# Three products of constants in each half phase without expert blocks, on TensorE

### Which function is being tuned?

```python
x = x + attn(ln(x))     # 16 heads of 8; scores l x m, softmax over l,
                        # att = softmax(einsum('blhd,bmhd->blmh', q, k) * scale, axis=2)
                        # out = einsum('blmh,blhd->blhd', att, v): v times a row's sum of att
x = x + ffn(ln(x))      # 8 experts, top 2 of gate logits, relu(x @ w1[e]) @ w2[e], 128 -> 512 -> 128
x = x + scan(ln(x))     # 16 states: two cumulative sums over the 256 tokens, exp and division
x = x + ffn(ln(x))
```

### What does the change do?

A new function `keep_busy` is called twice in every half phase of phases 0 to 17. In a half phase that belongs to a run it does nothing. Elsewhere PE makes products of two constant 128 x 128 matrices (`ones` and `upto`) into `hb[0]`, whose result nobody reads: one ahead of the half phase's sums and scores, two behind them. Behind the first run, it waits for the last copy out of the bank by the run before. Phases 0 to 17 have 288 half phases, 178 of them without a run: 0 to 95, 130 to 159, 198 to 223 and 262 to 287.

```diff
+            def keep_busy(n, half, times):
+
+                k = n * HALVES + half
+                spans = [(p * HALVES + h, p * HALVES + h + halves) for p, h, halves in (RUN_FIRST[run] for run in RUNS)]
+                if any(first <= k < last for first, last in spans):
+                    return
+                over = sum(last <= k for first, last in spans)
+                if over:
+                    pe.wait_ge(*run_dve.at(f"o{NBS[over - 1] - 2 + NBS[over - 1] % 2}", over - 1))
+                for _ in range(times):
+                    pe.matmul(hb[0][:, 0:P], ones[:], upto[:], start=True, stop=True)
+
...
                     run_downs(n, half)
+                    if n < NSEQ + 2:
+                        keep_busy(n, half, 1)
                     if half == 0 and ct is not None:
                         scan_sums(ct, 7)
...
                         attn_score(n, at, round_of(half) + HALVES)
+                    if n < NSEQ + 2:
+                        keep_busy(n, half, 2)
                     run_half(n, half)
```

### Where does the old version spend its time?

One profiled execution on the slowest core, in us unless ns is written; L12 is line 12 of the kernel. 1 busy time (PEld: TensorE's weight loads), 2 busy tenths in 40 slices (PEclk: granted clock), 3 DMA queues, 4 the chain that ended last, 5 costly groups with the idle time before them and its releaser, 6 DMA issues.

```text
span 1393.8 us, 18748 instructions
## 1 busy us (share of the span) xinstructions
PE 1046.8 (75%) x5203; PEld 755.3 (54%) x5203; DVE 887.3 (64%) x2958; ACT 723.5 (52%) x2042; POOL 636.0 (46%) x683
## 2 busy tenths in 40 slices
PE   3787779966999879798875577868886876845663
PEld 2455458744667534476642255656664763735553
DVE  3556656674788888687788876655765577543112
ACT  3777667764777756676754343544544433411110
POOL 3200400043354457553457787644576656655222
PEclk9555569955999865799976699989998997977787
DMA  8100226322333020233302244364535543644373
GB/s 254 49 0 1 85 80 181 120 88 63 99 114 107 29 72 18 69 117 104 113 8 78 69 128 148 112 192 144 175 114 172 179 143 119 182 145 149 110 233 109
DMA packets 105704, 155.79 MB, mean 112 GB/s; under 512 B 10017, under 2 KB 75681, under 8 KB 105473
## 3 DMA queue, kind: packets, MB, share of 16 engines
q1 hardware_dynamic: 92720, 134.31, 31.7%
q0 software_dynamic: 8528, 18.19, 4.3%
q10 hardware_dynamic: 4352, 2.10, 0.5%
HBM read 129.52 MB, written 29.23 MB: 114 GB/s over the span
## 4 chain that ended last, share of the span: by engine, by line
PE 50%; DVE 23%; ACT 9%; issue 7%; POOL 5%; DMA 3%; another core or an unknown queue 3%; SPq 1%; POOLq 0%; DVEq 0%; ACTq 0%
PE h_bank L1364 12%; PE sc_bank L1301 10%; PE h_bank L1373 9%; DVE Pw L954 6%; PE sc_bank L1242 4%; ACT sc_bank L711 4%; DVE rings L965 3%; PE mix_bank L1225 3%; PE prep_bank L1225 3%; DVE nmx_b L899 2%; ACT qk L702 2%; POOL xg L621 2%; PE h_bank L1355 2%; PE prep_bank L1209 2%
## 5 line engine op out<-in xcount | busy, mean ns | idle before, releaser
L573 POOL TENSOR_TENSOR rings<-Rs_b,Abc 128x512 f32<-128x512 f32 x128 | 163.0, 1276 | 280.4 <-DVE Pw L954 266.7
L711 ACT ACTIVATE sc_bank<-sc_bank,nmx_b 128x256 f32<-128x256 f32 x512 | 227.8, 447 | 60.7 <-DVE nmx_b L899 57.7
L1301 PE MATMUL sc_bank<-Pw,upto 128*128 128x512 f32 x256 | 167.7, 742 | 111.7 <-DVE Pw L954 109.8
L776 ACT ACTIVATE hid<-h_bank 128x512 f32<-128x512 f32 x191 | 113.2, 597 | 263.8 <-PE h_bank L1364 248.0
L1364 PE MATMUL h_bank<-xT,wring 128*128 128x128 f32 x1528 | 221.0, 303 | 17.5 <-DVE xT L1081 14.9
L1364 PEld LDWEIGHTS h_bank<-xT,wring 128*128 128x128 f32 x1528 | 204.0, 213 | 41.8 <-DVE xT L1081 24.1
L899 DVE TENSOR_REDUCE nmx_b<-sc_bank 128x2 f32<-128x512 f32 x256 | 173.0, 684 | 64.4 <-PE sc_bank L1242 51.1
L1373 PE MATMUL h_bank<-wring,hid 128*128 128x128 f32 x1528 | 199.8, 285 | 12.1 <-issue 6.1
L1373 PEld LDWEIGHTS h_bank<-wring,hid 128*128 128x128 f32 x1528 | 188.4, 199 | 16.3 <-issue 7.7
L634 POOL DMA_INDIRECT gbuf<-yg,pos x128 | 123.3, 963 | 119.9 <-DMA yg<-eos 58.3
L1090 DVE COPY eos<-h_bank 128x128 f32<-128x128 f32 x191 | 53.3, 288 | 195.3 <-PE h_bank L1373 156.5
(11 more groups left out here) (165 smaller groups left out, 1516.7 us busy)
## 6 DMA issues: line engine op xcount, KB each, us to landing
wring<-wcat SPq DMA_DIRECT2D x191, 512.0 KB
stage<-xg SPq DMA_DIRECT2D x41, 256.0 KB, 5.4
yg<-eos SPq DMA_DIRECT2D x41, 256.0 KB
wcat<-in_w SPq DMA_DIRECT2D x16, 256.0 KB, 5.7
X<-in_x SPq DMA_DIRECT2D x16, 128.0 KB, 5.5
xg<-xnb,pos POOLq DMA_INDIRECT x128
gbuf<-yg,pos POOLq DMA_INDIRECT x128
out<-X ACTq DMA_DIRECT2D x16, 128.0 KB
```

The lines of the kernel that those rows point to most:

```text
L573: pool.tensor_tensor(exp_slot(k).rearrange("p (n d) -> p n d", d=D), Rs[:, c].unsqueeze(1).broadcast_to([P, 4, D]), Abc[:, s].rearrange("p ...
L711: last = act.activation(s[:, c * L:(c + 1) * L], s[:, c * L:(c + 1) * L], ACT.Exp, bias=nmx_b[:, b % 2, c, r:r + 1], accum_out=Z_b[:, b % ...
L776: act.activation(hid[:, b % 2], hb[b % 2][:], ACT.Relu).then_inc(*run_act.done(f"h{b}", r))
L1301: last = pe.matmul(sc[2 + k % 2][:], w[:], v, start=(m == 0), stop=(m == len(products) - 1))
```

### How long did it take before?

| | before |
|---|---|
| median of 3 runs | 1391.96 us (1383.35 to 1396.37) |
| the profiled execution | 1395.55 us, its span 1393.8 us |
| mean granted TensorE clock | 0.796 of full |
| PE busy | 1046.8 us (75%) |
| DVE busy | 887.3 us (64%) |
| ACT busy | 723.5 us (52%) |
| POOL busy | 636.0 us (46%) |
| chain that ended last, by engine | PE 50%, DVE 23%, ACT 9%, issue 7%, POOL 5% |

### What happened to the run time?

Slower: a run takes 2.0% more time than it did.

| | before | after |
|---|---|---|
| median | 1393.12 us, 10 runs (1383.35 to 1396.37) | 1425.58 us, 10 runs (1408.31 to 1455.3) |
| ratio | | 1.0205, 95% interval 1.0164 to 1.0246 |
| profiled execution, its span | 1395.55, 1393.8 us | 1436.87, 1435.1 us |
| mean granted clock in it | 0.796 | 0.865 |
| PE busy | 1046.8 us | 1136.9 us |

The kernel is 2% slower, with a higher granted clock.

A forecast was written before the change was run, and what follows sets the result against it. Stretches without expert blocks were taken as bound by in-order chains through slow half-clock PE products, ACT close behind. Gains of 20, 5, 6 and 1 us, together about 32 us, gave 1,360 us, range 1,325 to 1,395.

The forecast's parts named there:

- The products lift the clock: Stretches without expert blocks: the added products would raise TensorE's granted clock from about 0.50, making its work shorter.
- Sum, if they lift the clock: Adding up the gains of all four stretches on condition that the clock rises: together about 32 us.
- The early stretch gives 0.2 to 0.3 us on 80 half phases, 20 us: First stretch: half phases of 1.9 us become 1.75 with the products, claimed to save 20 us.
- A product costs 0.25 us at full clock, twice that at half: Each added product on PE: about 0.25 us at full clock, 0.75 us per half phase, about twice that at half clock.
- From 275 to 350 us, 5 us less: Stretch granted 0.55: saves 5 us, since the staging of scattered rows does not shorten.
- From 490 to 590 us, 6 us less, from 700 to 800 us 1 us less: Two later stretches: 6 us saved with clock 0.64, PE 81 and DVE 77 of 100; 1 us with DVE 85 of 100.
- The strongest way to the other side: Early half phases stay at 0.50, each 1.1 us longer: near 1,495 us, or 1,427 if a third; slower by over 1%: 0.14.

### Why was the prediction wrong?

The main cause: where the clock stayed at 1.2 GHz or fell to it, three products in each half phase cost more time on TensorE than it had idle. That struck above all in phases 5 and 9, where GpSimd issues the scatters of a group's rows. With the products in these two phases alone the kernel took 1421.71 us, ratio 1.0218, as much as the whole change (1.0205). Phase 5 went from 33.5 to 49.3 us, with PE busy 44.0 of them at a granted clock of 0.50 throughout. Phase 9 went from 39.8 to 52.4 us at a mean clock of 0.66: PE was busy 36.0 us against 24.8, and idle about as long as before (16.4 against 15.0 us).

Phases 3 and 4 add to it when the clock falls there. In the changed kernel's profiled execution, 11 us above the median, it was at 0.50 for 44 of their 77 us, and they lost 15.5 us. With no products in phases 5 and 9 the kernel took 1402.55 us, its executions 1380.26 to 1425.56, the shorter ones at the higher clocks. In the stretches with the scan the raised clock changed nothing.

Point by point:

- *The products lift the clock.* Right in part: in the changed kernel's profile phases 1 and 2 ran at 1.00 where they had been at 0.50, and the mean rose from 0.796 to 0.865. But it was taken to hold over the whole early stretch, and the clock fell again at 111, 186 and 343 us. The step "Sum, if they lift the clock" failed here: its condition was applied to every stretch, also to those where PE stands idle for 11 and 18 us in the midst of the scatters.
- *The early stretch gives 0.2 to 0.3 us on 80 half phases, 20 us.* Mis-sized. The sum's own terms, 1.9 us a half phase before and 1.75 after, differ by 0.15 us, which is 12 us on 80. The terms themselves were near: phases 1 to 4 took 120.2 us before, 1.88 us a half phase, and 113.0 us, 1.77, with the clock at 1.00 all through them, in the profile with no products in phases 5 and 9. That is 0.11 us a half phase, as PE with the products is busy 26.5 of the 27.2 us of a phase. Phase 0, which has less other work, lost 5 us at full clock, so that the first 80 half phases were 2.4 us shorter there, not 20.
- *A product costs 0.25 us at full clock, twice that at half.* Right for products in a row: with eight in each half phase (1519.41 us) each of those beyond three added 0.22 us at full clock, and three added 0.45 us each at half clock ((43.9 - 22.2) / 48, PE's busy time over 16 half phases). With one alone (1426.58 us) it was 0.71.
- *From 275 to 350 us, 5 us less.* Wrong in sign: the 30 half phases 130 to 159 took 81.5 us against 69.0, nearly all of it in phase 9.
- *From 490 to 590 us, 6 us less, from 700 to 800 us 1 us less.* No gain came. With the products there alone the clock rose from 0.61 to 0.87 and from 0.68 to 0.83, and the kernel's ratio was 0.9966 (0.9929 to 1.0003). DVE is busy 74 to 76 us of the 90 to 94 of the first stretch; PE's clock does not set the pace there.
- *The strongest way to the other side* was this one: the products at half clock, 1.1 us more in each half phase, with 1,427 us if it held in a third of the early half phases. The size was right: 16 half phases at 0.50 took 44.7 us against 28.2, 1.03 us more each. The chance of 0.14 was too low, and the place was wrong, as phase 9 lies outside the early stretch. That 1,427 us is so close to the measured 1425.58 is in part luck: the third, 32 half phases, was not worked out from any row, and the 30 of phase 5 and of the stretch measured in phase 9 happen to be about as many.

How long the clock stays low in an execution goes with its time: of the changed kernel's executions the shortest took 1408.31 us at a mean clock of 0.887 and the longest 1455.3 at 0.849. With two levels, the time at half clock is twice (1 - clock) times the span, 318 and 439 us; 121 us more of it cost 47 us, 0.39 us for each. The phases say the same: 27.2 us at full clock and 44.7 at half, 1 - 27.2 / 44.7 = 0.39.

The Trainium skill, "TensorE: Matmul & The Clock Gate", section "Part 1: The HAM clock gate", gives 1.2 and 2.4 GHz as the two states of the clock gate, and says that activity releases the throttle. The two levels agree with the clock's records here (only 0.5 and 1.0). That activity releases the throttle does not agree with one stretch of this trace: from 111 to 155.5 us PE was busy all 44.5 us at 0.50 by the profile, in which the ends of products are modelled.

That the stands in phases 5 and 9 let the clock fall is read from their order in time (stand from 183.9, fall at 186.2 us) and not shown by a run. Why results of PE are taken up late during the scatters, and what made the clock fall at 111 us, where PE had just waited 0.73 us for DVE, stays open.

### What carries over to other kernels?

Filler work that is to raise a clock must be paid from idle time at the low clock, not at the high one: here PE had 6.0 us idle in a phase of 28.2 at half clock, three products a half phase cost 21.7, and wherever the clock did not follow they made the phase longer. First ask what a full clock is worth in the stretch: with ACT busy 75% of a phase it gave 1 us in 28 beside the filler, and nothing in the stretches with the scan. Let a gain in a sum be the difference of the two lengths that stand in it: 1.9 and 1.75 us gave 0.15, not 0.2 to 0.3.

### What did the runs show that was not expected?

- A PE that is never idle can stay at half clock: busy 44.5 of 44.5 us at 0.50 with three products a half phase, and 33.5 of 34.4 with one. With eight it stayed at 1.00 for 170 us.
- While GpSimd issues 16 scatters in a row (0.96 us each), products of PE are taken up late: one recorded from 181.63 to 182.66 us was read by ACT at 193.40. The longest stands of PE there were 11.4 and 18.4 us in the changed kernel, against 4.9 and 5.4 before, while its idle time in all was much the same: 11.4 us in phase 5 against 11.8, and 18.4 in phase 9 against 15.0.
